# Another order of the first stages, and another layout of the V scratch, in a transformer layer on eight cores

## The diff under test

The list of jobs is built in another order. In a chunk V and K jobs take turns, and KN of the chunk before moves from the first V job into the first K job after it. In chunks 4, 8 and 12 the first four Q jobs stand between the V jobs and the other twelve between V and K; Q jobs of the last stage stay behind chunk 15. The V scratch has the head group outermost. GpSimd issues the V stores of chunk 0. The K and V weights are loaded as float32 by SyncE into staging buffers and converted by ScalarE, where GpSimd's queue converted them on the way; the first Q weights are loaded after that. Nine small loads of constants become one. A clearing of the probability buffer on GpSimd moves ahead of its wait for the exponential.

```diff
     for r in range(NCH):
-        big = [("V", r, t4) for t4 in range(4)] + [("K", r, g) for g in range(4)]
+        vs = [(("V", r, i), []) for i in range(4)]
+        ks = [(("K", r, i), []) for i in range(4)]
         if r == 0:
+            big = vs + ks
...
+        elif r % 4 == 0:
+            s = r // 4 - 1
+            qs = [(("Q", s, h), []) for h in range(16)]
+            big = [x for pair in zip(vs, qs) for x in pair] + qs[4:] + ks
+            for t, (_, inside) in zip(nxt, vs + ks):
+                inside.append((7, t))
+            vs[0][1].append((13, ("KN", r - 1, 0)))
+            qs[1][1].append((8, ("CK", s, 0)))
...
-        elif r:
-            inside[0].append((13, ("KN", r - 1, 0)))
+            big = [x for pair in zip(vs, ks) for x in pair]
+            for t, (_, inside) in zip(nxt, big):
+                inside.append((7, t))
+            ks[0][1].append((13, ("KN", r - 1, 0)))
+        jobs += big
...
-    v_scr = nc.dram_tensor("v_scr", [128, 64, 4, 129], BF16, kind="Internal").ap()
+    v_scr = nc.dram_tensor("v_scr", [4, 128, 64, 129], BF16, kind="Internal").ap()
...
+        def store_v(e, a, b):
+            job_evicted(e, ("V", a, b))
+            e.dma_start(out=v_scr[:, :, 4 * a + b, :].rearrange("g p c -> p g c"),
+                        in_=vst[b % 2][:, :, :]).then_inc((s_vst if a else s_vst0)[b % 2], 16)
...
         def sync_program(e):
-            for j in range(1, 6):
+            for i in range(4):
+                load_wkv(i)
+            for j in range(1, 4):
+                load_x(j)
+            load_wkv(4)
+            load_wkv(5)
+            e.dma_start(out=cst[:], in_=cst_in[:, :]).then_inc(s_const, 16)
             e.dma_start(out=ktab[:], in_=ktab_in[0]).then_inc(s_ktab, 16)
+            for i in range(6, 8):
+                e.wait_ge(s_wkv, i - 5)
+                load_wkv(i)
+            load_x(4)
+            load_x(5)
             for j in range(6, 8):
                 e.wait_ge(s_xn, j - 5)
+                load_x(j)
-            e.dma_start(out=bvs[:], in_=bv_t[:, :]).then_inc(s_const, 16)
-            e.dma_start(out=sgs[:], in_=sg_t[:, :]).then_inc(s_const, 16)
...
-                                in_=v_scr[:, 16 * j:16 * j + 16, g, :]
+                                in_=v_scr[g][:, 16 * j:16 * j + 16, :]
...
         def gpsimd_program(e):
-            for i in range(4):
-                e.dma_start(out=wvb[:, 2048 * i:2048 * (i + 1)],
-                            in_=wv[:, 2048 * i:2048 * (i + 1)]).then_inc(s_wv_ld[i], 16)
...
+                        if em % 4 == 2:
+                            if i >= 4:
+                                e.wait_ge(s_av, i - 3)
+                            e.memset(ptb[i % 4][:, :, 128 * (em // 4):32 * em], 0.0)
                         e.wait_ge(s_p, i + 1)
-                        if em % 4 == 2:
-                            e.memset(ptb[i % 4][:, :, 128 * (em // 4):32 * em], 0.0)
...
-                    if kind == "V" and b == 3:
+                    if kind == "V" and a == 0:
+                        store_v(e, a, b)
...
+            def cast_wkv(i):                       # ScalarE
+                e.wait_ge(s_wst[i % 6], 16 * (i // 6 + 1))
+                dest = wvb if i < 4 else wkb
+                e.activation(out=dest[:, 2048 * (i % 4):2048 * (i % 4 + 1)], in_=wst[i][:],
+                             func=AF.Identity).then_inc(s_wkv, 1)
```

More of the change, by code:

```diff
@@ L43, in job_order @@
     for r in range(NCH):
-        big = [("V", r, t4) for t4 in range(4)] + [("K", r, g) for g in range(4)]
         nxt = [("T", 4 * (r + 1) + i // 2, i % 2) for i in range(8)] if r + 1 < NCH else []
-        inside = [[] for _ in range(8)]
+        vs = [(("V", r, i), []) for i in range(4)]
+        ks = [(("K", r, i), []) for i in range(4)]
         if r == 0:
+            big = vs + ks
             for i in range(3):
-                inside[i] = [(3, ("T", i + 1, 0)), (9, ("T", i + 1, 1))]
+                vs[i][1].extend([(3, ("T", i + 1, 0)), (9, ("T", i + 1, 1))])
@@ L50, in job_order @@
             for i in range(4):
-                inside[4 + i] = [(4, nxt[2 * i]), (10, nxt[2 * i + 1])]
-        else:
[L53 to L57, removed]
-        elif r:
-            inside[0].append((13, ("KN", r - 1, 0)))
[L60 to L69, removed]
+                ks[i][1].extend([(4, nxt[2 * i]), (10, nxt[2 * i + 1])])
+        elif r % 4 == 0:
[6 more added lines that the diff above has]
+            qs[1][1].append((8, ("CK", s, 0)))
+            for g in range(3):
+                qs[4 * g + 4][1].append((12, ("QN", s, g)))
+                qs[4 * g + 5][1].append((8, ("CQ", s, g)))
+            ks[0][1].append((13, ("QN", s, 3)))
+            ks[1][1].append((13, ("CQ", s, 3)))
+        else:
+            big = [x for pair in zip(vs, ks) for x in pair]
+            for t, (_, inside) in zip(nxt, big):
+                inside.append((7, t))
+            ks[0][1].append((13, ("KN", r - 1, 0)))
@@ L70, in job_order @@
+        jobs += big
+    qs = [(("Q", 3, h), []) for h in range(16)]
+    qs[0][1].append((12, ("KN", 15, 0)))
+    qs[1][1].append((8, ("CK", 3, 0)))
+    for g in range(3):
+        qs[4 * g + 4][1].append((12, ("QN", 3, g)))
+        qs[4 * g + 5][1].append((8, ("CQ", 3, g)))
+    jobs += qs
     for o in range(16):
@@ L258, in build_program @@
     wd_d = nc.dram_tensor("wd8", [128, 16, 44 * 128], U8, kind="ExternalInput").ap()
[L259 to L261 removed]
     ktab_in = nc.dram_tensor("ktab", [16, 128, 1024], F32, kind="ExternalInput").ap()
     qtab_in = nc.dram_tensor("qtab", [4, 128, 1024], F32, kind="ExternalInput").ap()
[L264 to L265 removed]
+    idm_in = nc.dram_tensor("idm", [128, 256], F32, kind="ExternalInput").ap()
     out = nc.dram_tensor("out", [16, 128, OWN], F32, kind="ExternalOutput").ap()
     kt_scr = nc.dram_tensor("kt_scr", [4, 128, T], BF16, kind="Internal").ap()
[L269 removed]
+    v_scr = nc.dram_tensor("v_scr", [4, 128, 64, 129], BF16, kind="Internal").ap()
     xo_scr = nc.dram_tensor("xo_scr", [16, 128, OWN], BF16, kind="Internal").ap()
@@ L313, in build_program @@
     QT = R3 + NSLOT * (4096 + 4128)
[L315 to L321, removed]
+    cst = take("cst_s", [128, 148], F32)
+    bqs, bks, bvs, bos = cst[:, 0:16], cst[:, 16:20], cst[:, 20:24], cst[:, 24:40]
+    sgs, sus, sds, id4 = cst[:, 40:84], cst[:, 84:128], cst[:, 128:144], cst[0:4, 144:148]
     ident_bf = take("ident_bf", [128, 128], BF16)
-    id4 = take("id4", [4, 4], F32)
     maskb = take("maskb", [128, 2, 64], BF16)
@@ L346, in build_program @@
     xe = [at(f"xe{i}", R3 + 8192 * i, [128, D], F32) for i in range(4)]
-    ident_f = at("ident_f", R3 + 32768, [128, 128], F32)
-    mask_f = at("mask_f", R3 + 33280, [128, 128], F32)
+    idm_f = at("idm_f", R3 + 32768, [128, 256], F32)
+    WST = [QT, QT + 8192, QT + 16384, R2, R2 + 8192, R2 + 16384, QT, QT + 8192]
+    wst = [at(f"wst{i}", WST[i], [128, 2048], F32) for i in range(8)]
     xbuf = [xb[0], xb[1]] + xe + [xb[j % 2] for j in range(6, 64)]
@@ L389, in build_program @@
         s_vones = sem("v_ones")
-        s_wk_ld = [sem(f"wk_ld{i}") for i in range(4)]
-        s_wv_ld = [sem(f"wv_ld{i}") for i in range(4)]
+        s_wst = [sem(f"wkv_ld{i}") for i in range(6)]
+        s_wkv = sem("wkv_cast")
         s_x_ld = [sem(f"x_ld{i}") for i in range(2)]
@@ L416, in build_program @@
         s_vst = [sem(f"v_st{i}") for i in range(2)]
+        s_vst0 = [sem(f"v_st_first{i}") for i in range(2)]
         s_xost = sem("own_st")
@@ L462, in job_evicted, with v_buffer_free @@
                     e.wait_ge(s_bgev[b], n)
+        def store_v(e, a, b):
+            job_evicted(e, ("V", a, b))
+            e.dma_start(out=v_scr[:, :, 4 * a + b, :].rearrange("g p c -> p g c"),
+                        in_=vst[b % 2][:, :, :]).then_inc((s_vst if a else s_vst0)[b % 2], 16)
+        def v_buffer_free(e, a, b):
+            n = 4 * a + b
+            if 2 <= n < 6:
+                e.wait_ge(s_vst0[b % 2], 16 * (n // 2))
+            elif n >= 6:
+                e.wait_ge(s_vst[b % 2], 16 * ((n - 4) // 2))
         def x_loaded(e, j):
@@ L472, in kv_stored @@
             e.wait_ge(s_kst[g % 2], 16 * (2 * r + g // 2 + 1))
-            e.wait_ge(s_vst[0], 32 * (r + 1))
-            e.wait_ge(s_vst[1], 32 * (r + 1))
+            for i in range(2):
+                e.wait_ge(s_vst0[i], 32)
+                if r:
+                    e.wait_ge(s_vst[i], 32 * r)
         def on_scalar(job):
@@ L500, in sync_program, with load_wkv @@
-            e.dma_start(out=bks[:], in_=bk_t[:, :]).then_inc(s_const, 16)
-            e.dma_start(out=id4[:], in_=ident_in[0:4, 0:4]).then_inc(s_const, 16)
-            e.dma_start(out=ktab[:], in_=ktab_in[0]).then_inc(s_ktab, 16)
+            e.dma_start(out=idm_f[:], in_=idm_in[:, :]).then_inc(s_id, 16)
+            def load_wkv(i):
+                src = wv if i < 4 else wk
+                e.dma_start(out=wst[i][:], in_=src[:, 2048 * (i % 4):2048 * (i % 4 + 1)]
```

(63 more changed lines are left out.)

30 lines of the change are left out of this document (8 added, 22 removed).

## The computation

```python
xn = _layernorm(x, axis=-1)                      # x: [2, 8192, 2048] f32
# attention: 16 query heads, 4 key/value heads, head size 128, causal, rotary positions
q = (xn @ Wq + bq);  k = (xn @ Wk + bk);  v = (xn @ Wv + bv)
q, k = _rope(q, k, t)                            # k, v are shared by 4 query heads each
scores = jnp.einsum('bhtd,bhTd->bhtT', qh, kh) / jnp.sqrt(128)
attn = jnp.einsum('bhtT,bhTd->bhtd', softmax(scores + causal), vh) @ Wo + bo
# feed-forward: uint8 weights, W = (wq - 128) * scale[:, None], 2048 -> 5632 -> 2048
ffn = down(silu(gate(xn)) * up(xn))
x = x + attn + ffn
```

## Where the time went without the edit

| | us |
|---|---|
| three timed runs | 4143.77, 4607.17 (median), 4812.53 |
| profiled execution | 4150.89 |
| its span on the slowest core (cores 4107.5 to 4149.3) | 4149.3 |
| TensorE matmul busy | 3866.2 (93%) |
| VectorE busy | 1423.8 (34%) |
| ScalarE busy | 1478.0 (36%) |
| load of a V block from the scratch (x40, 516 KB), issue to landing | 8.0 |
| load of a K block from the scratch (x40, 512 KB), issue to landing | 5.3 |
| store of a V tile (x64, 129 KB), issue to landing | 2.8 |
| load of a Q weight tile (x64, 512 KB written), issue to landing | 5.9 |
| DMA packets, all / of them under 512 B | 227744 / 97640 |

### Profiler output for the unedited kernel

The page is one execution under the profiler, slowest core; times in us unless marked ns, Lnnn a source line. Parts: engine busy times, 40 slices in busy tenths (PEclk is TensorE's granted clock), DMA queues, the critical chain, the costliest instruction groups (busy, mean ns, idle before and its releaser), DMA issues.

```text
span 4149.3 us, 66720 instructions; the slowest of 8 cores (4107.5 to 4149.3 us)
## 1 busy us (share of the span) xinstructions
PE 3866.2 (93%) x25236; PEld 2052.5 (49%) x25236; DVE 1423.8 (34%) x1999; ACT 1478.0 (36%) x1778; POOL 386.8 (9%) x910
## 2 busy tenths in 40 slices
PE   4768878999999998999999999999999999999998
PEld 2334444555566665666665444444444444444443
DVE  5756674555434423211011222222222222222221
ACT  1213335666677777888884000000000001010000
POOL 0002222222211111111111000000000000000000
PEclk8889899999999999999999999999999999999999
DMA  7464345334433145434344411111223211111222
GB/s 180 130 160 96 110 128 98 117 95 132 80 94 100 49 99 121 103 90 108 87 93 97 118 38 40 38 40 46 69 93 105 75 38 39 39 39 45 86 89 81
DMA packets 227744, 361.29 MB, mean 87 GB/s; under 512 B 97640, under 2 KB 134760, under 8 KB 219240
## 3 DMA queue, kind: packets, MB, share of 16 engines
q1 hardware_dynamic: 212456, 302.48, 24.8%
q0 software_dynamic: 14976, 54.53, 8.2%
HBM read 346.40 MB, written 65.08 MB: 99 GB/s over the span
## 4 chain that ended last, share of the span: by engine, by line
PE 82%; DVE 7%; DMA 6%; issue 3%; SPq 1%; ACT 1%; POOL 0%; DVEq 0%; ACTq 0%; POOLq 0%
PE P L1073 15%; PE P L1081 15%; PE P L1227 14%; PE P L1124 11%; PE P L1104 10%; PE P L1182 4%; PE P L1204 4%; PE P L1195 4%; PE P L1177 3%; DMA wqb<-wq_t 3%; DVE stats L743 2%; DMA xt<-x_ownT 2%; DVE rb L799 1%; PE P L1171 1%; DVE t L801 1%
## 5 line engine op out<-in xcount | busy, mean ns | idle before, releaser
L1011 ACT ACTIVATE ptb<-P,ccol 128x1024 bf16<-128x1024 f32 (+7 forms) x1280 | 1220.2, 966 | 565.0 <-PE P L1104 478.2
L1124 PE MATMUL P<-vring,ptb 128*128 128x129 bf16 x8704 | 712.2, 221 | 36.3 <-DVE attb L836 22.4
L1124 PEld LDWEIGHTS P<-vring,ptb 128*128 128x128 bf16 x8704 | 593.8, 98 | 280.1 <-issue 67.7
L1104 PE MATMUL P<-qt,kring 128*128 128x512 bf16 (+7 forms) x2560 | 672.3, 345 | 1.7 <-ACT ptb L1011 1.0
L1053 ACT ACTIVATE fgo<-P,sgs 128x512 f32<-128x512 f32 x176 | 121.3, 689 | 1467.1 <-PE P L1073 1467.1
L1073 PE MATMUL P<-xnf,wgb 128*128 128x512 bf16 x2816 | 622.1, 379 | 3.0 <-DMA xnf<-xo_scr 1.9
L1081 PE MATMUL P<-xnf,wub 128*128 128x512 bf16 x2816 | 622.1, 379 | 0.0
L1227 PE MATMUL P<-gu,wdb 128*128 128x512 bf16 x2816 | 608.1, 379 | 0.0
L1073 PEld LDWEIGHTS P<-xnf,wgb 128*128 128x128 bf16 x2816 | 275.2, 98 | 335.7 <-issue 4.0
L1081 PEld LDWEIGHTS P<-xnf,wub 128*128 128x128 bf16 x2816 | 275.7, 98 | 332.1
L1227 PEld LDWEIGHTS P<-gu,wdb 128*128 128x128 bf16 x2816 | 275.6, 98 | 332.2
(11 more groups left out here) (75 smaller groups left out, 1936.6 us busy)
## 6 DMA issues: line engine op xcount, KB each, us to landing
xb<-x_perm SPq DMA_DIRECT2D x60, 1024.0 KB, 5.8
wqb<-wq_t POOLq DMA_DIRECT2D x64, 512.0 KB, 5.9
wg<-wg SPq DMA_DIRECT2D x88, 256.0 KB, 2.7
wu<-wu SPq DMA_DIRECT2D x88, 256.0 KB, 3.0
wd<-wd SPq DMA_DIRECT2D x32, 704.0 KB, 6.4
vring<-v_scr SPq DMA_DIRECT2D x40, 516.0 KB, 8.0
kring<-kt_scr SPq DMA_DIRECT2D x40, 512.0 KB, 5.3
wob<-wo_t POOLq DMA_DIRECT2D x32, 512.0 KB, 8.9
```

The source lines that it names most:

```text
L1011: e.activation(out=ptb[i % 4][:, :, c0:512], in_=SB[i % 2][:, :, c0:512], func=AF.Exp, scale=EXPS, bias=ccol[:, h:h + 1]).then_inc(s_p, 1)
L1104: mm = e.matmul(out=SB[i % 2][:, t, c0:512], lhsT=kring[n % NSLOT][:, kt * 128:(kt + 1) * 128], rhs=qt[:, h * 512 + c0:(h + 1) * 512], sta ...
L1124: mm = e.matmul(out=AVQ[:, qi, 0:129], lhsT=ptb[i % 4][:, t, qi * 128:(qi + 1) * 128], rhs=vring[n % NSLOT][:, kt, :], start=(p == 0 and t ...
```

## Forecast, written ahead of the run

TensorE was taken to bound the kernel nearly everywhere but its front, the first seven slices. The terms 15 + 40 + 30 + 5 + 15 - 10 = 95 us off 4143.77 us gave a forecast of 4050 us, range 3995 to 4105.

## Measured

The edit saved 1.2% of the run time.

| | before | after |
|---|---|---|
| undisturbed timed runs, us | 4143.77, 4149.01 | 4095.34, 4100.12 |
| ratio, with 95% interval | | 0.9883 [0.984, 0.9925] |
| span of the profiled execution, us | 4149.3 | 4098.3 |
| TensorE matmul busy, us | 3866.2 | 3858.4 |
| DMA packets, of them under 512 B | 227744, 97640 | 172586, 45424 |

The kernel is 1.2% faster, some 49 us where 95 were forecast. (Executions with a lower clock on one die, of which both kernels had some, are left out of the ratio.) The whole gain stands by the first output projection matmul, 48.8 us earlier; what follows adds nothing. The first scores come no earlier, but chunk 4's four V jobs now stand ahead of them.

A forecast was written before the change was run, and what follows sets the result against it.

The forecast's parts named there:

- 40 us here: Chunk starts: key norms wait 61.7 us for VectorE; norms a job later and alternating V and K jobs take back 40.
- The step that failed: Query projections wait 50.5 us for weights; V jobs between the first four and long-row V loads take back 30.
- The front, 15 us expected: Chunk 0: TensorE stands 18.9 us behind a V store queued on SyncE; GpSimd issuing these stores gives 15 back.
- The 10 us that the prediction set against the gains: Loss from doubled K and V weight bytes written, ScalarE conversion, V stores in four pieces, VectorE limiting early chunks: 10 us.
- its rival in which the weights hold back x and the waits only change their names: Staged weights delay x tiles 4 to 7 and stores, VectorE keeps chunk length: about 4165 us; no separate chance given.
- The clearing ahead of the exponential: Mask buffer cleared ahead of the exponential: saves 5 us of a 12.6 us wait.
- The lower clock: Fewer stalls mean fewer matmuls at the lower clock: an estimated 15 us gained.
- The row of the clock: First seven profile slices (726 us): granted clock said to be 8 or 9 tenths in five of them.
- the terms of 30 and 15 us: Query projections' waits for weights, 30 us expected back; chunk 0's wait behind a V store, 15 us expected back.

## Review

### Why the prediction was right in its direction and wrong in its size

**Main cause: V and K jobs in turns.** Without the turns the whole rest of the change is worth 0.28% (ratio to before 0.9972 [0.9959, 0.9984]); with them it is 1.17% (0.9883 [0.984, 0.9925]); the turns alone, put on the kernel before, gave 0.62% (0.9938 [0.9907, 0.9968]), 26 us. Before, four K jobs in a row gave VectorE four ropes together with the next tokens' norms, and the key norms, 13 matmuls into the next chunk's first job, found their last input missing: 9.6 to 9.8 us of idle TensorE at the start of each of chunks 1 to 3, and 1.87 us for norms that take 1.02. In turns, and with the norms one job later, VectorE's work is spread: from 96 to 225 us it is busy for 112.98 of 129 us instead of 93.53, and from one chunk's norms to the next it is 37.9 and 39.1 us instead of 45.3 and 46.9. The prediction had 40 us here; 26 alone and 35 within the change were measured. This term was right, somewhat too large alone.

**The step that failed: two waits were counted as time won, though other waits of about the same length took their place.** The prediction saw TensorE wait 50.5 us for Q weights and counted 30 as won by putting V jobs between Q jobs and loading V in long rows. The wait did fall to 21.4 us, but the order of the Q jobs won nothing: with the Q jobs put back together the wait rose to 44.0 us (37.7 to 45.5 by core), and the kernel took 4099.4 us (median) against 4095.34 and 4100.12. What came in its place shows between 225 and 300 us, where the Q weights cost 21.3 us with the Q jobs together and 2.6 with V jobs between them. From 225 to 272 us the DMA engines show a share of 0.98 to 1.05: ten ring loads, a 2 MB store of the own tokens, x and Q weights all come due then. The V jobs moved in there need V buffers, those need V stores, and these stood behind that data: 13.8 to 21.7 us by core, in place of the Q weights. With these stores issued by GpSimd the first of them landed 8.5 us after its issue instead of 38.0, but a tile of x landed after 40.0 us instead of 24.4, and the time stayed (4094.01 and 4100.1 us). With 3 MB moved to a later place the wait was 10.2 us at most instead of 13.8 to 21.7, and attention started 10 us earlier; whether it was the bytes or the shorter queue on SyncE, that run does not tell. Nor is it known what held the Q weights after 300 us, where 31 of the 50.5 us stood before and 19 after.

The Trainium skill says on its page "DMA: Bandwidth & Descriptors", section "Issuing engines are not separate DMA queues", that transfers of all issuing engines end up on the same 16 DMA engines and interleave there. By the same section of the Trainium skill, starting transfers on several engines saves only the time of issuing, which it calls usually small. The kernel's time agrees, 4094 to 4100 us either way. But the issuing was not small here: that store's issue held SyncE for 26.2 us, and GpSimd for 0.77.

**The front, 15 us expected, gave nothing.** The prediction laid the 18.9 us that TensorE stood behind a V store to SyncE's queue, and with GpSimd issuing the stores that wait did go. What it had wrong is that TensorE would be free then: in the same change the weights moved ahead of x on SyncE's queue, and two other waits, for x tiles 1 and 4, took 11.1 to 14.7 us each. The key norms of chunk 0 start at 108.95 us against 108.76. With the weights loaded the old way the waits for x went and the store's came back (13.7 us), at 4094.73 and 4100.36 us: now the store stood behind the weights on GpSimd's own queue, and took 24.9 us to land instead of 9.8. In all three arrangements the DMA engines are at 0.94 to 0.98 until 56 us. No run had the x tiles clear of the weights and the V stores clear of both the weights and the small loads of constants, so what such a front would give is open. The 10 us that the prediction set against the gains, and its rival in which the weights hold back x and the waits only change their names, named the right suspects, but as a small price beside the gain, when here they took all of it.

**What an earlier start is worth was not asked.** The forecast added up waits as if each reached the end. Attention's first scores start at 286.5 us before and 289.6 after; with 3 MB moved away, at 279.5. Of these last 10 us 4 are left at the first gate matmul, and about 7 between the median times, within the overlap of the two intervals. With the Q jobs put back together they start at 266.0 us, ahead of four V jobs instead of behind them, and at the first output projection nothing of it is left (1660.1 us against 1660.3).

**The small terms.** The clearing ahead of the exponential was put at 5 us. In the changed kernel the wait for GpSimd did not move (12.6 to 12.4 us); on the turns alone it fell from 13 to 8 us and the ratio from 0.9938 to 0.9901, with overlapping intervals. The layout took 55158 packets away and alone gave 0.9996 [0.9974, 1.0017]; on top of the turns 0.9911, again within the overlap. The 23 us between the turns alone (median 4121.1) and the whole change (4097.7) are themselves within overlapping intervals. With the order of the Q jobs and the loading of the weights worth nothing, clearing and layout are what is left for them, beside the V stores of chunk 0 and the joined loads of constants, which no run undid; which of them holds how much is open. The lower clock was put at 15 us, with no row behind the figure: on the six cores whose records are complete in both profiles TensorE's matmul time fell by 0 to 17 us, 13 in the median. That size was about right, but it is no gain of its own beside the turns, whose norms at the lower clock are part of it. The row of the clock was misread, too: it shows 8 or 9 tenths in all of the first seven slices, not in five, and 8 in four of them.

The measured time lies at the slow end of the stated range of 3995 to 4105 us, 50 us from the forecast of 4050. It got there because the terms of 30 and 15 us came to nothing.

### What to carry to other kernels

When a wait for a transfer is taken away, ask what else is due in that stretch: here, with the DMA engines' share near 1, the wait found another name each time, and another issuing engine or another order only chose the name. What helped there was to move transfers that nobody needed yet out of the stretch, though what reached the end of the kernel stayed within the noise. A wait behind a chain on another engine (VectorE's ropes here) can be taken back by spreading that engine's work over jobs that don't need it and by moving the consumer one job later. Before adding up waits, ask of each what the stage would do with the time: undoing one part at a time showed one reordering to be worth 35 us, and another, which took 23 us off the wait for Q weights, nothing.

### What was not expected of the hardware

How long a V store of 129 KB takes to land depended on what its issuing engine had issued before, more than on the share of the DMA engines. From GpSimd, with the weights ahead of it on the same engine, it took 24.9 us; with the weights on SyncE, 9.8 us, at shares of 0.98 and 0.94. From SyncE, behind ten ring loads and a 2 MB store, it took 38.0 us, 26.2 of them in the issue itself; from GpSimd in the same stretch, 8.5 us. The median store took 2.8 us in the kernel before. And 55158 packets less, a quarter of all, brought a V block's load only from 8.0 to 7.2 us and the kernel nothing that could be measured by itself.
